# Dispatch transfers of a mixture of experts issued one at a time, four images instead of five ahead of the experts, and spare rows and gates moved out of the MLP stage

## The chip, the cores and the metric

The kernel runs on one NeuronCore of one Trainium2 chip. The metric is the device time of one execution in microseconds. TensorE is called PE, VectorE DVE, ScalarE ACT, GpSimd POOL and SyncE SP, as in the profile.

## The reference, cut to what matters

Eight images of 1024 tokens with 128 channels go through a convolution, an attention block with an MLP, and a mixture of experts. The first two are left out here. The MLP and the experts compute

```python
h2 = layer_norm(x, norm2_g, norm2_b)
x  = x + gelu(h2 @ W1.T + b1) @ W2.T + b2            # 8192 tokens, 128 -> 512 -> 128
flat = layer_norm(x).reshape(-1, 128)
probs = softmax(flat @ router_w.T)                    # 8 experts
topk_probs, topk_idx = top_k(probs, 2)
gates = topk_probs / (sum(topk_probs) + 1e-9)
y = (silu(flat @ w1[e].T) * (flat @ w3[e].T)) @ w2[e].T   # for the two chosen experts e, 128 -> 341 -> 128
out = x + gates[0] * y[0] + gates[1] * y[1]
```

## The kernel before

The program is a row of blocks (`nc.Block()`), each with one instruction stream per engine; a block ends when all its streams have ended. The change touches two of them, called here the MLP block (code from L1335 on) and the expert block (from L1792 on). Around them lie the convolution and attention before, and the last block, which weighs the experts' rows with the gates and adds them.

**The MLP block** works on 16 chunks of 512 tokens (two chunks are one image) in steps -3 to 18. A chunk is normalised by POOL (`norm`, L1570, four instructions of 128 tokens, into one of two buffers `ht`), turned, multiplied up and down on PE, gelu on ACT. POOL normalises the first 8 chunks ahead of everything else. Three steps after an image's second chunk the image is routed: ACT writes its normalised rows into one of NX = 4 buffers `hx` (`rows`, L1518), PE turns them and multiplies with the router, DVE picks two experts (`top`), counts ranks on PE, and writes the destination of each row into `didx` (`spot`, L1675). Image 7 is routed in step 17 and spotted in step 18.

**Dispatch.** A row goes to its place in the table `xs` in HBM, sorted by expert, with an indirect DMA that POOL issues (`dispatch`, L1240): 16 of them an image, 8 tiles of 128 tokens times two experts, 128 rows of 520 bytes each. In the MLP block POOL does this for images 0 to FIRST-1, FIRST = 5, without a wait between two of them, and after each pair of dispatches it does one `norm` of the remaining 8 chunks. Images 4 to 7 reuse the buffers of images 0 to 3: `rows`, `top` and `spot` of image b wait until all 16 dispatches of image b-4 have landed.

**End of the MLP block.** DVE makes the table of slots (`table`: which 128 rows of `xs` each slot takes, and of which expert), fills `spare` with zero rows, and computes the gates from `ex`, for which ACT does an exponential. SP writes `spare` to the end of `xs` and behind the rows of each expert (L1342, L1346: one transfer and eight).

**The expert block** runs 136 slots. SP loads 128 rows of `xs` for each slot (L1807), eight slots ahead. PE turns them (L1846), three slots ahead of the slot that it finishes, and multiplies (L1857 to L1874); ACT writes the result into one of 16 buffers `yt` (L1910); POOL scatters it into `mixed` by indirect DMA (L1814). The buffer of slot n comes free when the scatter six later has been issued and this one has landed. POOL also dispatches what remains: LEAD = 4 dispatches first, then one ahead of each scatter. The first SURE slots hold only rows of the first FIRST images; before the load of slot SURE SP waits for all dispatches of all images and all spare rows:

```python
SURE = FIRST * BT * 2 - (EXPERTS - 1)          # 16 * FIRST - 7
for n in range(SLOTS):
    if n == SURE:
        all_dispatched(BATCH)
        sp.wait_ge(filled, 16 * (EXPERTS + 1))
```

Of the kernel before, what the change touches and what calls it, by code (L numbers as in the profile page):

```python
# [9 lines left out]
ALU = mybir.AluOpType  # L10
ACT = mybir.ActivationFunctionType
# [34 lines left out]

FIRST = 5
SEGS = 3 * EXPERTS + 1  # L50
C_SEG = C_SPARE + EXPERTS
C_SEGC = C_SEG + 9 * SEGS
# [65 lines left out]
def conv_attn_moe(nc, x, w_red, b_red, w_tap, b_tap, n1g, n1b, wq, wkv, wproj, bproj,  # L118
# [4 lines left out]
    with ExitStack() as ctx:  # L123
        def sb(name, shape, dt=F32, scope=ctx):
            return scope.enter_context(nc.sbuf_tensor(name, shape, dt))
# [4 lines left out]
        def sem(name, scope=ctx):  # L130
            return scope.enter_context(nc.semaphore(name))
# [173 lines left out]
        with ExitStack() as ph:  # L305
# [37 lines left out]
            def w(eng, name, count):  # L343

                if not isinstance(count, int) or count > 0:
                    eng.wait_ge(S[name], count)
# [888 lines left out]
        dispatched = [sem(f"dispatched{r}") for r in range(NX)]  # L1235
        filled = sem("filled")

        def dispatch(pool, b, j, k):

            pool.indirect_dma_start(xs, bass.IndirectOffsetOnAxis(didx[b % NX][:, j, k:k + 1], 0),  # L1240
                                    hx[b % NX][:, j, :], None).then_inc(dispatched[b % NX], 16)
# [5 lines left out]
        with ExitStack() as ph:  # L1247
# [22 lines left out]
            dsum = sb("dsum", [P, BT, 2], scope=ph)  # L1270
            upper = sb("upper", [P, P], BF16, scope=ph)
            ones = sb("ones", [P, P], BF16, scope=ph)
            tail = sb("tail", [P, EXPERTS], mybir.dt.int32, scope=ph)
            count = sb("count", [EXPERTS, 2], scope=ph)
            whole = sb("whole", [EXPERTS, 2], mybir.dt.int32, scope=ph)
            tiles = sb("tiles", [EXPERTS, 3], scope=ph)
# [3 lines left out]
            inside = sb("inside", [SEGS, COLS], scope=ph)  # L1280
            where = sb("where", [SEGS, P], scope=ph)
            base_f = sb("base_f", [P, COLS], scope=ph)
            rsum = sb("rsum", [P, TILES], scope=ph)
            S = {name: sem("m_" + name, ph) for name in
                 ("ht_ready", "ht_turned", "h_full", "h_low", "up", "gelu", "down", "t1", "stats", "fold", "hx_ready",
                  "names", "x_turned", "hc_ready", "logit", "top", "chosen", "ranked", "spot", "placed_", "counted", "chain",
                  "spare_ready", "tail_ready", "set_up", "over", "expd", "w2_loaded", "w_turned", "w_out", "w_low",
                  "tiles_ready", "segs", "inside_ready", "table")}
            FOLD, TOP, SPOT = 16, 6, 3
            STEP0, STEPS = -3, CHUNKS + 3  # L1290

            raw2 = res[:, 0:22, :].rearrange("p k c -> p (k c)")[:, 0:EXPERTS * HID].rearrange("p (e h) -> p e h", h=HID)
            RAW2_TILES = 22
            ex = res[:, 40:44, :].rearrange("p k c -> p (k c)").rearrange("p (t e) -> p t e", e=EXPERTS)
            spare = res[:, 44:53, :].rearrange("p k c -> p (k c)")[:, 0:EXPERTS * ROW].rearrange("p (e c) -> p e c", c=ROW)

# [36 lines left out]
            with nc.Block() as block:  # L1335
                @block.sync
                def _(sp):

                    w(sp, "ht_ready", (RAW2_TILES + CT - 1) // CT)
                    sp.dma_start(raw2, w2.rearrange("e c h -> c e h")).then_inc(S["w2_loaded"], 16)  # L1340
                    w(sp, "spare_ready", 1)
                    sp.dma_start(xs[EMPTY:EMPTY + EXPERTS * P, :].rearrange("(e p) c -> p e c", p=P), spare[:, :, :]).then_inc(filled, 16)  # L1342
                    w(sp, "tail_ready", 1)
                    for e in range(EXPERTS):
                        a = sp.value_load(tail[0:1, e:e + 1], min_val=0, max_val=EMPTY - P)
                        sp.dma_start(xs[bass.ds(a, P), :], spare[:, e, :]).then_inc(filled, 16)  # L1346

                @block.tensor
                def _(pe):
# [134 lines left out]
                def _(act):  # L1484
# [67 lines left out]
                            rows(2 * fold_of[n] + 1)  # L1552
                    act.preload_act_table(ACT.Exp)
                    w(act, "over", 1)
                    act.activation(ex[:, :, :], ex[:, :, :], ACT.Exp).then_inc(S["expd"], 1)

                @block.gpsimd
                def _(pool):
                    def weights_low(g):
                        _, dst, low = groups[g]  # L1560
                        w(pool, "w_out", g + 1)
                        pool.tensor_tensor(low, WHOLES[g % len(WHOLES)], dst.bitcast(F32), ALU.subtract).then_inc(S["w_low"], 1)

                    AHEAD = 8

                    def norm(m, j):
                        if j == 0:
                            w(pool, "ht_turned", m - 1)
                        t = m * CT + j
                        ins = pool.tensor_scalar(ht[m % 2][:, j, :], res[:, t, :], sc_c2[:, t:t + 1], sc_d2[:, t:t + 1], ALU.mult, ALU.add)  # L1570
                        if j == CT - 1:
                            ins.then_inc(S["ht_ready"], 1)

                    for m in range(AHEAD):
                        for j in range(CT):
                            norm(m, j)
                        for g in W_STEPS[m - 3] if m - 3 < 3 else []:
                            if g < 2 * EXPERTS:
                                weights_low(g)
                    for b in range(FIRST):  # L1580
                        w(pool, "hx_ready", 2 * b + 2)
                        w(pool, "names", b + 1)
                        w(pool, "placed_", b + 1)
                        for j in range(BT):
                            for k in range(2):
                                dispatch(pool, b, j, k)
                            m = AHEAD + 2 * b + j // CT
                            if m < CHUNKS:
                                norm(m, j % CT)

                @block.vector
                def _(dve):
# [116 lines left out]
                        chain[0] += 1  # L1709
                        dve.wait_ge(S["chain"], chain[0])  # L1710

                    def each(v, k):
                        return v.rearrange("p (t a) -> p t a", a=1).to_broadcast([P, TILES, k])

                    def table():

                        dve.drain()
                        dve.sem_inc(S["chosen"], 1)
                        w(dve, "counted", 1)
                        dve.tensor_tensor(tail[:, :], count_out, cst[:, C_PLACE:C_PLACE + EXPERTS], ALU.add).then_inc(S["tail_ready"], 1)  # L1720

                        dve.tensor_scalar(count[:, 0:1], tiles_out[:, 0:1], 1.0 / P, -0.5 + 0.5 / P, ALU.mult, ALU.add)
                        link(dve.tensor_scalar(count[:, 1:2], tiles_out[:, 1:2], 1.0 / P, (P - 1.0) / P - 0.5 + 0.5 / P, ALU.mult, ALU.add))
# [14 lines left out]
                        dve.tensor_copy(expert_f[:, :], expert_out)  # L1738
                        dve.tensor_copy(expert[:, :], expert_out)

                    for n in range(STEP0, STEPS - 1):
                        step(n)
                    table()
                    step(STEPS - 1)
                    dve.memset(spare[:, :, 0:P], 0.0)
                    dve.memset(spare[:, :, P + 1:ROW], -1.0)
                    dve.tensor_copy(spare[:, :, P], cst[:, C_SPARE:C_SPARE + EXPERTS])

                    dve.tensor_tensor(ex[:, :, :], best[:, :, :], best[:, :, 0:1].to_broadcast([P, TILES, EXPERTS]),
                                      ALU.subtract).then_inc(S["over"], 1)  # L1750
                    dve.drain()
                    dve.sem_inc(S["spare_ready"], 1)
                    w(dve, "expd", 1)
                    link(dve.tensor_reduce(rsum[:, :], ex[:, :, :], AX.X, ALU.add))
                    link(dve.scalar_tensor_tensor(rsum[:, :], rsum[:, :], 1e-9, ex[:, :, 0], ALU.mult, ALU.add))
                    link(dve.tensor_tensor(rsum[:, :], rsum[:, :], ex[:, :, 1], ALU.add))
                    link(dve.reciprocal(rsum[:, :], rsum[:, :]))
                    dve.tensor_tensor(gates[:, :, :], ex[:, :, 0:2], each(rsum[:, :], 2), ALU.mult)
                    dve.drain()


# [3 lines left out]
        with ExitStack() as ph:  # L1765
# [7 lines left out]
            hm = [sb(f"hm{r}", [P, HIDP], scope=ph) for r in range(2)]  # L1773
            hmt = [sb(f"hmt{r}", [P, len(HT), P], scope=ph) for r in range(2)]
            yt = [sb(f"yt{r}", [P, P], scope=ph) for r in range(RY)]
            S = {name: sem("e_" + name, ph) for name in
                 ("x_turned", "x_high", "x_low", "h1", "h3", "silu", "h_ready", "h_turned", "ht_ready", "y", "y_ready", "y_free",
                  "place_picked")}
            loaded = [sem(f"xg_loaded{r}", ph) for r in range(R)]
            scattered = [sem(f"scattered{r}", ph) for r in range(RY)]  # L1780
            xb, hb, yb = banks[0], banks[1], banks[2:4]
# [10 lines left out]
            with nc.Block() as block:  # L1792
                @block.sync
                def _(sp):
                    def all_dispatched(images):
                        for r in range(min(NX, images)):
                            sp.wait_ge(dispatched[r], 16 * 2 * BT * len(range(r, images, NX)))

                    all_dispatched(FIRST)
# [4 lines that stand above are left out]
                        w(sp, "x_turned", n - R)  # L1804
                        w(sp, "place_picked", n - R)
                        a = sp.value_load(base[0:1, n:n + 1], min_val=0, max_val=EMPTY + (EXPERTS - 1) * P)
                        sp.dma_start(xg[n % R][:, :], xs[bass.ds(a, P), :]).then_inc(loaded[n % R], 16)  # L1807

                @block.gpsimd
                def _(pool):  # L1810
# [7 lines left out]
                            pool.sem_inc(S["y_free"], 1)  # L1818

                    pool.sem_inc(S["y_free"], RY)  # L1820
                    LEAD = 4
                    for d in remaining[:LEAD]:
                        dispatch(pool, *d)
                    for n in range(SLOTS):
# [88 lines left out]
                def _(dve):  # L1913
# [17 lines left out]
                    for n in range(-3, SLOTS):  # L1931
# [6 lines left out]
                        if n >= 0:  # L1938
# [2 lines left out]
                            dve.scalar_tensor_tensor(sidx[n % RY][:, :], xg[n % R][:, P + 1:ROW], expert_f[:, n:n + 1], xg[n % R][:, P:P + 1],  # L1941
                                                     ALU.is_equal, ALU.add).then_inc(S["place_picked"], 1)

# [78 lines left out]
```

## Time and profile before

| | us |
|---|---|
| median of 3 runs | 972.05 (971.03 to 973.27) |
| the profiled execution | 974.97 |
| its span, first to last instruction | 973.2 |
| PE busy in the span | 772.9 (79%) |
| DVE busy | 626.5 (64%) |
| POOL busy | 489.8 (50%) |
| ACT busy | 430.4 (44%) |
| dispatches, POOL, 128 of them | 124.6 busy |
| scatters, POOL, 136 of them | 130.2 busy |

The profile is of one execution. A busy share is an average over stages that have different limits; the rows further down go stage by stage. On POOL the duration of an indirect DMA is the issuing of it; the transfer lands later.

### The profile page before, as it was taken

How to read it: one execution, taken by the hardware profiler on the slowest of the kernel's cores; microseconds unless marked ns; L12 is line 12 of the kernel's file. 1: busy time of each engine (PE TensorE's matmuls, PEld its weight loads, DVE VectorE, ACT ScalarE, POOL GpSimd, SP SyncE). 2: the span in 40 equal slices, each digit the busy share in tenths (PEclk: the TensorE clock that was granted, in tenths of full speed). 3: DMA queues.
4: the chain of work that ended last, by engine and by line, in shares of the span. 5: the costliest groups of instructions: out<-in, count | busy, mean ns of one | idle time of the engine just before them, and what ended most of it. 6: DMA issues, size and time to landing. Idle time of an engine off the chain costs nothing. (4 is left out here: it accounts for less than half of the span.)

```text
span 973.2 us, 20217 instructions
## 1 busy us (share of the span) xinstructions
PE 772.9 (79%) x5351; PEld 657.9 (68%) x5351; DVE 626.5 (64%) x2116; ACT 430.4 (44%) x1152; POOL 489.8 (50%) x566
## 2 busy tenths in 40 slices
PE   2689888657988889679988886189999999999700
PEld 1233333246888888668877775189999999999700
DVE  3488988765777777604754635457777777777557
ACT  2233233046666666266544533134444444444334
POOL 0112112045677778664488871057777754444435
PEclk9999999968999999869997978579999999999955
DMA  5100100040000000001011110123333322222169
GB/s 147 43 23 23 43 0 0 1 116 1 1 1 2 1 1 2 1 1 58 26 45 48 45 52 10 44 73 89 86 86 89 87 73 66 67 67 67 45 210 308
DMA packets 59894, 52.26 MB, mean 54 GB/s; under 512 B 9532, under 2 KB 53140, under 8 KB 59796
## 3 DMA queue, kind: packets, MB, share of 16 engines
q1 hardware_dynamic: 40640, 29.14, 10.6%
q0 software_dynamic: 8448, 17.45, 5.3%
q10 hardware_dynamic: 10708, 4.47, 1.7%
q8 instruction: 48, 0.79, 0.3%
q14 instruction: 50, 0.41, 0.1%
HBM read 28.34 MB, written 22.69 MB: 52 GB/s over the span
## 5 line engine op out<-in xcount | busy, mean ns | idle before, releaser
L1814 POOL DMA_INDIRECT mixed<-yt,sidx x136 | 130.2, 958 | 99.8 <-ACT yt L1910 73.3
L1240 POOL DMA_INDIRECT xs<-hx,didx x128 | 124.6, 974 | 92.7 <-POOLq L1335 44.7
L1874 PE MATMUL bank<-w2T,hmt 128*128 (+1 forms) x816 | 113.5, 275 | 0.0
L597 DVE TENSOR_TENSOR res<-bank,norm 128x512 f32<-128x512 f32 x144 | 95.2, 685 | 25.1 <-PE bank L427 23.3
L1923 DVE TENSOR_TENSOR hm<-bank,sl 128x342 f32<-128x342 f32 x136 | 70.0, 515 | 49.8 <-ACT sl L1899 45.2
L1874 PEld LDWEIGHTS bank<-w2T,hmt 128*128 128x128 f32 (+1 forms) x816 | 101.7, 191 | 0.3 <-issue 0.2
L1910 ACT ACTIVATE yt<-bank 128x128 f32<-128x128 f32 x136 | 37.8, 278 | 138.1 <-PE bank L1874 138.1
L496 POOL TENSOR_TENSOR redu<-redu_full,redu 32x512 fp32r<-32x512 f32 x16 | 20.2, 1276 | 147.5 <-ACT redu L470 147.5
L427 PE MATMUL bank<-redu,w_taps 128*128 128x512 f32 x144 | 64.6, 489 | 14.6 <-DVE res L597 13.6
L427 PEld LDWEIGHTS bank<-redu,w_taps 128*128 128x128 f32 x144 | 25.5, 195 | 73.9 <-DVE res L597 44.9
L1899 ACT ACTIVATE sl<-bank 128x342 f32<-128x342 f32 x136 | 62.3, 458 | 20.4 <-PE bank L1859 2.1
L1917 DVE TENSOR_TENSOR xl<-bank,xh 128x128 fp32r<-128x128 f32 x136 | 39.7, 292 | 46.6 <-ACT xh L1894 46.6
L1865 PE MATMUL bank<-cst,hm 128*128 128x128 f32 (+1 forms) x408 | 67.2, 274 | 0.3 <-DVE hmt L1929 0.3
L1423 PE MATMUL bank<-downT,mgv 128*128 128x128 f32 x512 | 64.9, 288 | 0.0
L1423 PEld LDWEIGHTS bank<-downT,mgv 128*128 128x128 f32 x512 | 62.6, 203 | 0.1
L1021 POOL TENSOR_SCALAR sm<-sm,linv 128x192 f32<-128x192 f32 x64 | 48.8, 781 | 19.7 <-DVE linv L1148 19.7
L1865 PEld LDWEIGHTS bank<-cst,hm 128*128 128x128 f32 (+1 forms) x408 | 55.2, 146 | 2.8 <-issue 0.4
L1928 DVE COPY hmt<-bank 128x256 f32<-128x256 f32 x136 | 56.5, 415 | 0.6 <-PE bank L1865 0.6
L1857 PE MATMUL bank<-w1H,xh 128*128 x136 | 55.5, 408 | 0.0
L391 PE MATMUL bank<-res 128*32 128x512 f32 x384 | 52.9, 624 | 0.8 <-DVE res L597 0.8
L1846 PE MATMUL bank<-cst,xg 128*128 128x128 f32 x136 | 38.1, 280 | 18.0 <-DMA xg<-xs 18.0
L1503 ACT ACTIVATE mgv<-bank,col 128x512 f32<-128x512 f32 x64 | 43.7, 689 | 14.9 <-PE bank L1408 14.4
(302 smaller groups left out, 2085.3 us busy)
## 6 DMA issues: line engine op xcount, KB each, us to landing
xg<-xs SPq DMA_DIRECT2D x136, 65.0 KB
y<-mixed SPq DMA_DIRECT2D x16, 512.0 KB, 5.0
stage<-in_x SPq DMA_DIRECT2D x8, 512.0 KB, 3.9
out<-tok ACTq DMA_DIRECT2D x16, 256.0 KB, 5.0
mixed<-yt,sidx POOLq DMA_INDIRECT x136
xs<-hx,didx POOLq DMA_INDIRECT x128, 2.3
res<-in_L_ffn_w SPq DMA_DIRECT2D x1, 1364.0 KB, 6.5
raw<-in_L_ffn_w SPq DMA_DIRECT2D x8, 128.0 KB
```

The source lines that it names most:

```text
L391: ins = pe.matmul(convb[h][rows, :], sel[:, t, rows], prod[t], start=(r == 0), stop=(r == NR - 1), skip_group_check=True)
L427: pe.matmul(tapb[g % TB][:, :], w_taps[:, t * P:(t + 1) * P], redu[s][g // TAPS][:, :], start=True, stop=True).then_inc(S["taps"], 1)
L597: dve.tensor_tensor(prod[t].rearrange("p (h w) -> p h w", w=SIDE), tapb[g % TB][:, :].rearrange("p (h w) -> p h w", w=SIDE), norm[s][:, 16 ...
L1240: pool.indirect_dma_start(xs, bass.IndirectOffsetOnAxis(didx[b % NX][:, j, k:k + 1], 0), hx[b % NX][:, j, :], None).then_inc(dispatched[b ...
L1423: ins = pe.matmul(downb[:, c], gv[n % 2][:, k, c], downT[:, k, :], start=(k == 0), stop=(k == UPS - 1))
L1814: pool.indirect_dma_start(mixed, bass.IndirectOffsetOnAxis(sidx[n % RY][:, :], 0), yt[n % RY][:, :], None).then_inc(scattered[n % RY], 16)
L1857: pe.matmul(o, xh[r][:, :], wh[:, a], start=True, stop=False)
L1865: ins = pe.transpose(hb[0:m, k * P:(k + 1) * P], hm[n % 2][:, a:a + m], ident)
L1874: ins = pe.matmul(yb[n % 2][:, 0:P], hmt[n % 2][0:m, k, :], w2T[0:m, c], start=(k == 0), stop=(k == len(HT) - 1))
L1899: act.activation(sl[n % 2][:, :], h1b[n % 2][:, 0:HIDP], ACT.Silu).then_inc(S["silu"], 1)
L1923: dve.tensor_tensor(hm[n % 2][:, :], h3b[n % 2][:, 0:HIDP], sl[n % 2][:, :], ALU.mult).then_inc(S["h_ready"], 1)
L1928: dve.tensor_copy(hmt[n % 2][:, 0:2, :], hb[:, 0:2 * P].rearrange("p (k c) -> p k c", c=P))
```

## The change

In the MLP block POOL waits, before each dispatch but the first of an image, until the one before it has landed. FIRST becomes 4, so SURE becomes 57 and 64 dispatches remain for the expert block, of which LEAD = 12 come first. POOL does two `norm` after each pair of dispatches, so that the 8 chunks are spread over two images instead of four. DVE fills `spare` before step 17, and makes the table between steps 17 and 18, as before, with the subtraction for the exponential behind it. SP issues the nine transfers of spare rows in the expert block, behind the loads of slots 8 to 15. The five operations for the gates come at the end of DVE's stream in the expert block.

```diff
-FIRST = 5
+FIRST = 4
...
-                    w(sp, "spare_ready", 1)
-                    sp.dma_start(xs[EMPTY:EMPTY + EXPERTS * P, :].rearrange("(e p) c -> p e c", p=P), spare[:, :, :]).then_inc(filled, 16)
-                    w(sp, "tail_ready", 1)
-                    for e in range(EXPERTS):
-                        a = sp.value_load(tail[0:1, e:e + 1], min_val=0, max_val=EMPTY - P)
-                        sp.dma_start(xs[bass.ds(a, P), :], spare[:, e, :]).then_inc(filled, 16)
...
                         for j in range(BT):
                             for k in range(2):
+
+                                if j + k:
+                                    pool.wait_ge(dispatched[b % NX], 16 * (2 * BT * (b // NX) + 2 * j + k))
                                 dispatch(pool, b, j, k)
-                            m = AHEAD + 2 * b + j // CT
+
+                            m = AHEAD + 4 * b + j // 2
                             if m < CHUNKS:
-                                norm(m, j % CT)
+                                norm(m, j % 2 * 2)
+                                norm(m, j % 2 * 2 + 1)
...
-                    for n in range(STEP0, STEPS - 1):
+                    for n in range(STEP0, STEPS - 2):
                         step(n)
-                    table()
-                    step(STEPS - 1)
+
+                    w(dve, "ht_ready", CHUNKS)
                     dve.memset(spare[:, :, 0:P], 0.0)
                     dve.memset(spare[:, :, P + 1:ROW], -1.0)
                     dve.tensor_copy(spare[:, :, P], cst[:, C_SPARE:C_SPARE + EXPERTS])
+                    step(STEPS - 2)
+                    table()
                     dve.tensor_tensor(ex[:, :, :], best[:, :, :], best[:, :, 0:1].to_broadcast([P, TILES, EXPERTS]),
                                       ALU.subtract).then_inc(S["over"], 1)
-                    dve.drain()
-                    dve.sem_inc(S["spare_ready"], 1)
-                    w(dve, "expd", 1)
...
+                    step(STEPS - 1)
                     dve.drain()
...
                         sp.dma_start(xg[n % R][:, :], xs[bass.ds(a, P), :]).then_inc(loaded[n % R], 16)
+                        if n == R:
+                            sp.dma_start(xs[EMPTY:EMPTY + EXPERTS * P, :].rearrange("(e p) c -> p e c", p=P), spare[:, :, :]).then_inc(filled, 16)
+                        if n in range(R, R + EXPERTS):
+                            a = sp.value_load(tail[0:1, n - R:n - R + 1], min_val=0, max_val=EMPTY - P)
+                            sp.dma_start(xs[bass.ds(a, P), :], spare[:, n - R, :]).then_inc(filled, 16)
...
-                    LEAD = 4
+                    LEAD = 12
...
+                    dve.tensor_reduce(rsum[:, :], ex[:, :, :], AX.X, ALU.add).then_inc(S["gate"], 1)
...
+                    dve.drain()
```

## Rows read from the trace of the kernel before

**Rows 1.** Windows: each engine's busy time by stretch, PE's granted clock, DMA share.

```profile
core 0: us, PE busy (x) PEld busy (x) DVE busy (x) ACT busy (x) POOL busy (x), PEclk, DMA share, GB/s
472.00:567.00 95.00, 77.50 (x540) 69.01 (x539) 50.51 (x274) 47.79 (x94) 78.08 (x96) 0.93 0.14 45
600.00:631.00 31.00, 9.15 (x61) 8.00 (x61) 11.52 (x64) 6.48 (x14) 0.00 (x0) 0.50 0.11 32
634.00:644.00 10.00, 8.39 (x34) 7.54 (x34) 3.63 (x11) 2.48 (x7) 2.88 (x4) 0.54 0.31 75
644.00:919.00 275.00, 274.72 (x2139) 272.04 (x2138) 195.16 (x670) 120.40 (x400) 169.24 (x177) 1.00 0.27 75
```

**Rows 2.** Waits, 440 to 650 us: total, times, longest.

```profile
POOL xs L1240 <- POOLq L1335: 44.7, 1, 44.7
...
PE bank L1414 <- POOL mht L1570: 17.5, 7, 4.1
```

**Rows 3.** Timeline, first dispatches: start, duration, engine, line, tiles, idle before and releaser.

```profile
471.35 0.17 DVE L1675 CAST didx<-dsum 128x16 uint32<-128x16 f32 x1
...
472.52 1.20 POOL L1240 DMA_INDIRECT xs<-hx,didx  x1 [13.92 <-DVE didx L1675]
```

**Rows 4.** Line 1240, the dispatches.

```profile
DMA to landing us min/median/max: 2.3/2.3/3.4
```

**Rows 5.** Timeline late in the expert block, where POOL waits for each slot.

```profile
851.66 0.28 ACT L1910 ACTIVATE yt<-bank 128x128 f32<-128x128 f32 x1 [1.01 <-PE bank L1874]
...
852.69 0.96 POOL L1814 DMA_INDIRECT mixed<-yt,sidx  x1 [1.10 <-ACT yt L1910]
```

**Rows 6.** Timeline of POOL, last norm and last dispatch of the MLP block.

```profile
566.49 0.45 POOL L1570 TENSOR_SCALAR mht<-res,sc_c,sc_d 128x128 f32<-128x128 f32 x1
...
586.09 0.96 POOL L1240 DMA_INDIRECT xs<-hx,didx  x1 [0.30 <-issue]
```

**Rows 7.** Timeline, end of the MLP block: rows of images 6 and 7, table, spot, subtraction.

```profile
584.83 3.19 ACT L1518 ACTIVATE hx<-tok,mshift,mrstd 128x128 f32<-128x128 f32 x8 [1.29 <-DVE mshift L1617]
...
599.76 3.19 ACT L1518 ACTIVATE hx<-tok,mshift,mrstd 128x128 f32<-128x128 f32 x8 [4.23 <-DVE mshift L1617]
...
616.98 0.30 DVE L1739 CAST expert<-bank 128x144 int32<-128x144 f32 x1
...
618.35 0.17 DVE L1675 CAST didx<-dsum 128x16 uint32<-128x16 f32 x1
...
619.59 0.68 DVE L1749 TENSOR_TENSOR res<-best 128x512 f32<-128x512 f32 x1
```

**Rows 8.** Timeline of SP, 600 to 645 us.

```profile
620.35 0.39 SPq L1342 DMA_DIRECT2D xs<-res  x1
621.80 8.84 SPq L1346 DMA_DIRECT2D xs<-res  x8
631.90 8.24 SPq L1807 DMA_DIRECT2D xg<-xs  x8
```

**Rows 9.** Line 1335, the MLP block's end: durations in ns, first and last start.

```profile
L1335 POOLq DRAIN  x1: 21722/21722/21722, 571.9 to 571.9; - x1
...
L1335 SPq EVENT_SEMAPHORE  x1: 17/17/17, 631.0 to 631.0; - x1
```

**Rows 10.** Timeline, start of the expert block.

```profile
631.79 0.96 POOL L1240 DMA_INDIRECT xs<-hx,didx  x1 [44.74 <-POOLq L1335]
...
633.82 0.47 PE L1846 MATMUL bank<-cst,xg 128*128 128x128 f32 x1 [16.41 <-DMA xg<-xs]
...
644.02 0.27 PE L1846 MATMUL bank<-cst,xg 128*128 128x128 f32 x1
```

**Rows 11.** Timeline in the expert block: last dispatch, and the turn of slot 57.

```profile
752.59 0.96 POOL L1240 DMA_INDIRECT xs<-hx,didx  x1 [0.30 <-issue]
...
752.89 0.28 PE L1846 MATMUL bank<-cst,xg 128*128 128x128 f32 x1
```

**Rows 12.** Timeline, end of the expert block.

```profile
918.62 0.34 DVE L1941 SCALAR_TENSOR_TENSOR sidx<-xg,expert_f 128x1 uint32<-128x1 f32 x2
...
932.08 1.28 SPq L1960 DMA_DIRECT2D y<-mixed  x3
```

More of the change, by code:

```diff
@@ L1236, in conv_attn_moe @@
         filled = sem("filled")
+        tail = sb("tail", [P, EXPERTS], mybir.dt.int32)
+        ex = res[:, 40:44, :].rearrange("p k c -> p (k c)").rearrange("p (t e) -> p t e", e=EXPERTS)
+        spare = res[:, 44:53, :].rearrange("p k c -> p (k c)")[:, 0:EXPERTS * ROW].rearrange("p (e c) -> p e c", c=ROW)
         def dispatch(pool, b, j, k):
@@ L1272, in conv_attn_moe @@
             ones = sb("ones", [P, P], BF16, scope=ph)
-            tail = sb("tail", [P, EXPERTS], mybir.dt.int32, scope=ph)
             count = sb("count", [EXPERTS, 2], scope=ph)
@@ L1282, in conv_attn_moe @@
             base_f = sb("base_f", [P, COLS], scope=ph)
-            rsum = sb("rsum", [P, TILES], scope=ph)
             S = {name: sem("m_" + name, ph) for name in
@@ L1286, in conv_attn_moe @@
                   "names", "x_turned", "hc_ready", "logit", "top", "chosen", "ranked", "spot", "placed_", "counted", "chain",
-                  "spare_ready", "tail_ready", "set_up", "over", "expd", "w2_loaded", "w_turned", "w_out", "w_low",
+                  "set_up", "over", "w2_loaded", "w_turned", "w_out", "w_low",
                   "tiles_ready", "segs", "inside_ready", "table")}
@@ L1293, in conv_attn_moe @@
             RAW2_TILES = 22
-            ex = res[:, 40:44, :].rearrange("p k c -> p (k c)").rearrange("p (t e) -> p t e", e=EXPERTS)
-            spare = res[:, 44:53, :].rearrange("p k c -> p (k c)")[:, 0:EXPERTS * ROW].rearrange("p (e c) -> p e c", c=ROW)
             groups = [([(raw[0:m, e, k, :], m, P, a) for k, (a, m) in enumerate(HTP)],
@@ L1554, in _ @@
                     w(act, "over", 1)
-                    act.activation(ex[:, :, :], ex[:, :, :], ACT.Exp).then_inc(S["expd"], 1)
+                    act.activation(ex[:, :, :], ex[:, :, :], ACT.Exp)
                 @block.gpsimd
@@ L1710, in link @@
                         dve.wait_ge(S["chain"], chain[0])
-                    def each(v, k):
-                        return v.rearrange("p (t a) -> p t a", a=1).to_broadcast([P, TILES, k])
                     def table():
@@ L1719, in table @@
                         w(dve, "counted", 1)
-                        dve.tensor_tensor(tail[:, :], count_out, cst[:, C_PLACE:C_PLACE + EXPERTS], ALU.add).then_inc(S["tail_ready"], 1)
+                        dve.tensor_tensor(tail[:, :], count_out, cst[:, C_PLACE:C_PLACE + EXPERTS], ALU.add)
                         dve.tensor_scalar(count[:, 0:1], tiles_out[:, 0:1], 1.0 / P, -0.5 + 0.5 / P, ALU.mult, ALU.add)
@@ L1747, in _ @@
                     dve.tensor_copy(spare[:, :, P], cst[:, C_SPARE:C_SPARE + EXPERTS])
+                    step(STEPS - 2)
+                    table()
                     dve.tensor_tensor(ex[:, :, :], best[:, :, :], best[:, :, 0:1].to_broadcast([P, TILES, EXPERTS]),
                                       ALU.subtract).then_inc(S["over"], 1)
-                    dve.drain()
-                    dve.sem_inc(S["spare_ready"], 1)
-                    w(dve, "expd", 1)
[L1754 to L1758, printed above, removed]
+                    step(STEPS - 1)
                     dve.drain()
@@ L1775, in conv_attn_moe @@
             yt = [sb(f"yt{r}", [P, P], scope=ph) for r in range(RY)]
+            rsum = sb("rsum", [P, TILES], scope=ph)
             S = {name: sem("e_" + name, ph) for name in
                  ("x_turned", "x_high", "x_low", "h1", "h3", "silu", "h_ready", "h_turned", "ht_ready", "y", "y_ready", "y_free",
-                  "place_picked")}
+                  "place_picked", "gate")}
             loaded = [sem(f"xg_loaded{r}", ph) for r in range(R)]
@@ L1942, in _ @@
                                                      ALU.is_equal, ALU.add).then_inc(S["place_picked"], 1)
+                    dve.tensor_reduce(rsum[:, :], ex[:, :, :], AX.X, ALU.add).then_inc(S["gate"], 1)
+                    w(dve, "gate", 0)
+                    dve.scalar_tensor_tensor(rsum[:, :], rsum[:, :], 1e-9, ex[:, :, 0], ALU.mult, ALU.add).then_inc(S["gate"], 1)
+                    w(dve, "gate", 1)
+                    dve.tensor_tensor(rsum[:, :], rsum[:, :], ex[:, :, 1], ALU.add).then_inc(S["gate"], 1)
+                    w(dve, "gate", 2)
+                    dve.reciprocal(rsum[:, :], rsum[:, :]).then_inc(S["gate"], 1)
+                    w(dve, "gate", 3)
+                    dve.tensor_tensor(gates[:, :, :], ex[:, :, 0:2],
+                                      rsum[:, :].rearrange("p (t a) -> p t a", a=1).to_broadcast([P, TILES, 2]), ALU.mult)
+                    dve.drain()
         with ExitStack() as ph:
```

## The prediction

> **What bounds the kernel now.** I read first the windows by stage, then in each stage the wait that ends last, then the POOL and SP timelines beside it. From 472 to 567 us POOL is busy for 78 of 95 us, with dispatches and norms in turn, and PE for 77.5 at a granted clock of 0.93 [rows 1]; PE's own wait there is for the norms, 17.5 us in seven pieces [rows 2], so POOL's queue sets the pace of the chunks. From 600 to 631 PE is busy for 9 of 31 us at a granted clock of 0.50, the 1.2 GHz level of 2.4 [rows 1]: this is one chain, the rows of image 7 on ACT (599.76), routing, table (ends 616.98 + 0.30 = 617.28), spot (ends 618.35 + 0.17 = 618.52), subtraction [rows 7], then SP's nine transfers of spare rows, the last issued at 630.64 [rows 8], and the block ends at 631.0 [rows 9]. POOL waits 44.7 us for that end [rows 2]. From 644 to 919 PE is busy for 274.7 of 275 us at full clock [rows 1]: the expert block is PE's, and POOL, at 169 us, has room. A slot takes (752.89 - 644.02) / 53 = 2.054 us, since the turn at 644.02 is slot 4's and the one at 752.89 slot 57's [rows 10, 11].
>
> The sum is made on the profiled execution: 974.97 us, of which 973.2 are the span and 1.8 lie around it. It stands 2.9 us above the median of the runs, 972.05, a constant that I leave in place: the change of the sum is added to the median. A difference of 0.2%, 2 us, is what can be told from none.
>
> **The wait between two dispatches.** Today a dispatch takes 0.96 us and the next starts 0.30 later [rows 6], 1.26 in all. With the wait, the next starts when the last has landed and POOL has woken. Landing comes 2.3 us after the start (median and minimum; maximum 3.4) [rows 4]. I take 2.35, near the median. Waking is seen where POOL has nothing queued: ACT's result is ready at 851.66 + 0.28 = 851.94, the scatter starts at 852.69, 0.75 us later [rows 5]; for the first dispatch it was 472.52 - 471.52 = 1.00 [rows 3]. I take 0.75, from the row that repeats for every slot. One waited dispatch costs 2.35 + 0.75 = 3.10 us. Bounds: below, 2.3 with waking free and 2.60 with the 0.30 of the queue; above, 3.4 + 1.00 = 4.40.
>
> Queued behind the waiting dispatch on POOL are the two norms of the pair and every later dispatch. The norms (2 of 0.45, [rows 6]) fit into the landing time: 0.96 + 2 x 0.5 is under 2.35. A chunk is normalised every 4 x 3.10 = 12.4 us. The last of them: the 16th dispatch of image 1 starts at 472.52 + 30 x 3.10 + 2.1 = 567.6 (2.1 is a dispatch and two norms with their gaps, between two images, where there is no wait), its norms end at 569.6; today at 566.94 [rows 6]. So the double norms only hold PE's pace, and the 17.5 us of waits stay.
>
> Who waits for the dispatches themselves: ACT's rows of image 4 + b, which need the buffer of image b. Landings of the last dispatch of image 1, 2, 3: 472.52 + 30 x 3.10 + 2.1 + 2.35 = 570; 472.52 + 45 x 3.10 + 4.2 + 2.35 = 618.6; 472.52 + 60 x 3.10 + 4.2 + 1.26 + 2.35 = **666.3**. Today the rows of image 6 are written at 584.83, of image 7 at 599.76 [rows 7]. Both now wait on POOL. Between the two lie 14.9 us of other work, so that image 7 could go at 618.6 + 15 = 634: image 3's landing at 666.3 ends last.
>
> From there the chain of today follows: rows to end of table 617.28 - 599.76 = 17.5, subtraction 0.68, spot 618.52 - 617.28 = 1.24, and the way from the last instruction to the block's end as today (631.0 - 630.64) 0.36 [rows 7 to 9], 19.8 in all. POOL's drain ended at 571.9 + 21.7 = 593.6, 6.6 after its last dispatch [rows 6, 9]; in the new kernel 672, covered. The block ends at 666.3 + 19.8 = 686.1, **55.1 us later**. In this the moved spare rows are in: without the waits the block would end 19.8 instead of 31.2 after the rows of image 7, 11.4 us earlier. The filling of spare goes into DVE's wait for the rows of image 7 and costs nothing; without that cover it would be about 1 us.
>
> By the Trainium skill (DMA: Bandwidth & Descriptors, "Anatomy of one DMA — SWDGE (gpsimd) path") a transfer from POOL's queue takes 2.0 us plus its bytes over 436e3, most of it the receipt of the write, and the sequencer's share is about 50 ns. For 66,560 bytes that is an estimate of 2.15 us, all told; the trace has 2.3 to landing, close, but 0.75 more for waking in place of 0.05. By the page's 2.15 the block would end at 629.
>
> **Four images ahead, 64 dispatches in the expert block.** POOL starts 0.8 us after the block begins (631.79) [rows 10], and its instructions follow at 1.26 as today [rows 11]. The last dispatch has 12 + 2 x 51 = 114 before it (12 of LEAD, then 51 pairs with a scatter): it starts, in today's times, at 631.79 + 114 x 1.26 = 775.4 and lands at 777.7. Only then does SP load slot 57 (SURE; today 73, and the last dispatch starts at 752.59 [rows 11], some 30 us before slot 73 is needed). SP takes 0.9 from its release to the issue and PE turns 1.92 after that, as at the block's start (631.0, 631.90, 633.82) [rows 8 to 10]: 780.5. PE needs slot 57 at 752.89 [rows 11]. **PE stands 27.6 us.** POOL's backlog also holds buffers of yt, but it ends before the stall does and is inside it. After the stall the clock climbs again: at the start, at 0.54 [rows 1], four turns took 644.02 - 633.82 = 10.2 us in place of 8.2 [rows 10], so **2.0 us** more. Bounds of this part: 24 (SP and PE woken at once, no clock lost) to 32.
>
> **Moved without a price.** The nine transfers on SP: 0.39 and 8.84 / 8 = 1.1 each [rows 8], next to a load of about 1.03 (8.24 / 8) for slots 8 to 15, so 2.1 a slot beside PE's 2.05, covered by loads eight slots ahead; 1 us if not. The five gate operations, some 2 us on DVE, come after its last sidx at 918.96; the next block begins at 932.08 [rows 12].
>
> **Sum.** 55.1 + 27.6 + 2.0 = 84.7: 1059.7 for a profiled execution, and 972.05 + 84.7 = **1057** for the median.
>
> **Rivals.**
> 1. *Waking is hidden*, and a waited dispatch costs 2.3 to 2.6. Each 0.1 us is 60 x 0.1 = 6 us of the block's end: 1009 to 1027. For it: in a queue only 0.30 passes. Against it: rows 5 and 3, where the queue is empty, as it would be here. The page named above speaks for it, with 1000.
> 2. *The stall at slot 57 doesn't come*, because POOL's work in the expert block overlaps more than today: 1057 - 29.6 = 1027. Against it: dispatches and scatters follow each other at 1.26 without a break today, and DMA engines are at 0.27 [rows 1].
> 3. *Landing is late* when a dispatch goes alone, as for the 3.4 [rows 4]: 4.40 a dispatch, 78 us more, 1135.
> 4. *Faster than before*: a transfer alone in its queue lands and wakes POOL so early that image 3 isn't waited for. The place is ACT's wait for image 7. PE's 17.5 us and the 11.4 of SP's transfers would go, and some 5 us in which PE's clock was below full (0.93 in 95 us, [rows 1]), against 29.6 in the expert block: 968. It decides where the block ends 29.6 us earlier, at 601.4, that is image 3 landed by 581.6, which is a waited dispatch under 1.7 us. Against it: no dispatch landed in less than 2.3.
>
> **How the numbers follow.** Forecast 0.70 (its own range 1040 to 1080: a waited dispatch of 2.8 to 3.4), rival 1 0.13, rival 2 0.08, rival 3 0.05 (from 1085 up), rival 4 0.04. The range 1022 to 1085 holds the forecast, rival 2 and the upper part of rival 1. Faster by over 0.2%: 0.03, most of rival 4; within 0.2%: 0.02; slower 0.95.
>
> **What would show it.** Dispatches on POOL about 3.1 us apart in the MLP block (1.26: the wait does nothing; 2.3 to 2.6: rival 1); ACT's rows of image 7 at 666, released by a dispatch; the block's end at 686, 20 us behind; in the expert block POOL's last dispatch 144 us after the first, and PE standing 28 us before the turn of slot 57, released by the load, at the lower clock level after it. I am wrong if ACT's rows of image 7 wait for DVE as today, or if the gap before slot 57 is missing.

## The result and the profile after

The changed kernel takes 1032.88 us (median of 8 runs, 1031.27 to 1034.81); the kernel before, beside it, 972.67. The ratio is 1.0622, 95% interval 1.0608 to 1.0636: 60 us slower. The sign, and both places of the loss, were forecast; the size, +85 at 1057, was not: 24 us of the sum did not come.

The span grew from 973.2 to 1032.2, by 59.0. It is read at two block ends. First the windows of the kernel after (columns as in [rows 1]).

```profile
472.00:567.00 95.00, 79.05 (x570) 70.17 (x568) 51.22 (x276) 50.18 (x99) 49.47 (x68) 0.93 0.08 26
600.00:641.00 41.00, 12.30 (x68) 11.80 (x68) 9.93 (x63) 5.00 (x13) 14.36 (x15) 0.54 0.08 27
641.00:661.00 20.00, 9.15 (x61) 8.01 (x61) 7.60 (x53) 6.63 (x15) 0.00 (x0) 0.50 0.00 0
674.00:779.00 105.00, 105.00 (x818) 104.01 (x817) 74.07 (x256) 46.04 (x153) 79.58 (x84) 1.00 0.35 96
779.00:811.00 32.00, 3.37 (x26) 3.01 (x24) 2.58 (x9) 1.18 (x4) 23.85 (x25) 0.58 0.17 55
```

Two stretches are new: 600 to 641, where PE is busy 12 of 41 us and POOL issues dispatches one by one, and 779 to 811, where PE is busy 3 of 32 us in the middle of the expert block. The timeline of the kernel after says what each waits for (the answer to [rows 3, 6, 7, 10, 11]).

```profile
473.15 1.20 POOL L1244 DMA_INDIRECT xs<-hx,didx  x1 [13.95 <-DVE didx L1674]
...
484.46 1.01 POOL L1244 DMA_INDIRECT xs<-hx,didx  x1 [0.67 <-DMA xs<-hx,didx]
487.05 0.96 POOL L1244 DMA_INDIRECT xs<-hx,didx  x1 [1.58 <-DMA xs<-hx,didx]
...
598.74 0.96 POOL L1244 DMA_INDIRECT xs<-hx,didx  x1 [0.30 <-issue]
...
637.86 0.96 POOL L1244 DMA_INDIRECT xs<-hx,didx  x1 [1.89 <-DMA xs<-hx,didx]
640.65 3.18 ACT L1512 ACTIVATE hx<-tok,mshift,mrstd 128x128 f32<-128x128 f32 x8 [25.53 <-DMA xs<-hx,didx]
...
661.48 0.96 POOL L1244 DMA_INDIRECT xs<-hx,didx  x1 [22.66 <-POOLq L1335]
...
779.70 0.28 PE L1843 MATMUL bank<-cst,xg 128*128 128x128 f32 x1
...
805.43 0.96 POOL L1244 DMA_INDIRECT xs<-hx,didx  x1 [0.30 <-issue]
...
810.56 0.47 PE L1843 MATMUL bank<-cst,xg 128*128 128x128 f32 x1 [28.63 <-DMA xg<-xs]
...
814.68 0.29 PE L1843 MATMUL bank<-cst,xg 128*128 128x128 f32 x1
```

The first dispatch starts at 473.15. Image 3's dispatches run from 598.74 to 637.86, 15 waited steps of 2.61 us. ACT's rows of image 7 begin when the last has landed, at 640.65, after 25.5 us of waiting for it; before, they waited for DVE and came at 599.76 [rows 7]. The last dispatch of the expert block starts at 805.43, and PE turns slot 57 at 810.56, after 28.6 us. The waits of the kernel after in 440 to 680 us (as [rows 2]):

```profile
ACT hx L1512 <- DMA xs<-hx,didx: 58.9, 3, 25.5
...
PE bank L1408 <- POOL mht L1564: 9.2, 6, 2.6
```

And the block's end (as [rows 9]):

```profile
L1335 POOLq DRAIN  x1: 6492/6492/6492, 637.6 to 637.6; - x1
...
L1335 SPq EVENT_SEMAPHORE  x1: 17/17/17, 660.7 to 660.7; - x1
```

The account: block end 660.7 - 631.0 = 29.7; from it to the turn of slot 57, 810.56 - 660.7 = 149.9 against 752.89 - 631.0 = 121.9, 28.0 (PE's own wait is 28.6, and the first slots came about 1 us sooner); the next turn 4.1 us on in place of 2.05, 2.1. That is 59.8 of 59.0; the rest ran 0.8 shorter.

### The profile page after: what moved, and what is told of

Its sections match the earlier page's. It is cut to its first block and busy times, and to the rows that moved or that the text cites. A ratio compares the mean times of both kernels' runs of the same rounds, so it can differ in the third digit from the quotient of the medians.

```text
span 1032.2 us, 20216 instructions
## 1 busy us (share of the span) xinstructions
PE 772.2 (75%) x5351; PEld 657.7 (64%) x5351; DVE 625.6 (61%) x2116; ACT 431.0 (42%) x1152; POOL 488.2 (47%) x566
## 5 line engine op out<-in xcount | busy, mean ns | idle before, releaser
L1369 PE MATMUL bank<-cst,hx 128*128 128x128 f32 x64 | 13.1, 342 | 59.8 <-ACT hx L1512 57.6
L1862 PEld LDWEIGHTS bank<-cst,hm 128*128 128x128 f32 (+1 forms) x408 | 55.1, 146 | 2.9 <-issue 0.4
```

The costliest lines, as they stand in the source:

```text
L1862: ins = pe.transpose(hb[0:m, k * P:(k + 1) * P], hm[n % 2][:, a:a + m], ident)
```

## The experiments

In the edits below `after` is the changed kernel. Ratios are to the kernel before, run beside each.

**e1: `after` without the waits.**

```diff
-                                if j + k:
-                                    pool.wait_ge(dispatched[b % NX], 16 * (2 * BT * (b // NX) + 2 * j + k))
```

> The changed kernel without the waits for landing; four images, LEAD 12 and the moves stay. My theory (two separate costs): dispatches 1.26 apart, image 3 lands near 570, so ACT's rows of image 7 wait for DVE again and come at about 577 (599.8 before, less PE's 17.5 us of waits for norms and about 5 us of lower clock); the MLP block ends near 597 in place of 660.7; PE still stands about 28 us before slot 57. Together 1033 - 64 = 969, within 1% of the kernel before. Rival (the stall at slot 57 is a consequence of the late MLP block or of its transfers): it goes with the waits, and the time is about 939.

Ratio 0.9953 (0.9935 to 0.9971). The end of its MLP block (line 1335, as [rows 9]), and from its timeline the turns of slots 56 and 57:

```profile
L1335 SPq EVENT_SEMAPHORE  x1: 17/17/17, 599.2 to 599.2; - x1
```

```profile
717.08 0.28 PE L1841 MATMUL bank<-cst,xg 128*128 128x128 f32 x1
749.41 0.48 PE L1841 MATMUL bank<-cst,xg 128*128 128x128 f32 x1 [30.12 <-DMA xg<-xs]
```

Its first dispatch:

```profile
476.82 1.20 POOL L1244 DMA_INDIRECT xs<-hx,didx  x1 [13.94 <-DVE didx L1672]
```

The runs reach their first dispatch at different times, so the stage is counted from there. To the block's end it is 599.2 - 476.82 = 122.4 us, and 660.7 - 473.15 = 187.6 in `after`. The waits cost 65.2 us of MLP block (the ratios say the same, 0.067 of 972.67), and the stand at slot 57, the time in which PE stands idle, stays without them: two separate costs. Everything else in the change is worth more than the stand costs, so that this version is 0.5% faster than before.

**e2: e1 with five images again.**

```diff
-FIRST = 4
+FIRST = 5
...
-                    LEAD = 12
+                    LEAD = 4
```

> The changed kernel without the waits, and with five images and LEAD 4 as before; the moves and the two norms per pair stay. My theory: the MLP block ends near 597 (POOL ends its dispatches near 590, its drain near 596), nothing stands in the expert block: 972.7 - 34 = 939. Rival (POOL's five images now end last in the MLP block, because its norms come earlier): the block ends 10 us later, 949. Rival (the double norms give PE nothing): 961, as in the next run.

Ratio 0.9653 (0.9630 to 0.9675), as my theory had it. The block ends at 600.3, and its last engine is POOL: its drain runs to 578.3 + 21.8 = 600.1, while ACT was done at 596.8. So the first rival has a part of 3 us. Against e1, five images in place of four are worth 3.0%, 29 us. Line 1335 of e2:

```profile
L1335 POOLq DRAIN  x1: 21829/21829/21829, 578.3 to 578.3; - x1
...
L1335 SPq EVENT_SEMAPHORE  x1: 17/17/17, 600.3 to 600.3; - x1
```

**e3: the moves alone** (e2 with one norm per pair, as before).

```diff
-                            m = AHEAD + 4 * b + j // 2
+                            m = AHEAD + 2 * b + j // CT
                             if m < CHUNKS:
-                                norm(m, j % 2 * 2)
-                                norm(m, j % 2 * 2 + 1)
+                                norm(m, j % CT)
```

> The kernel before with the moved spare rows and gates alone: five images, LEAD 4, no waits, one norm per pair. My theory: the MLP block ends 19.8 us after the rows of image 7 in place of 31.2: 11.4 us less, 961. Rival (SP's nine transfers delay the loads of slots 8 to 15 and give it back): 968 to 972, with PE waiting for xg between slots 9 and 20.

Ratio 0.9901 (0.9885 to 0.9918), 9.7 us. Between e3 and e2 lie the double norms: 2.5% more. Its first dispatch, and its block's end:

```profile
475.82 1.20 POOL L1244 DMA_INDIRECT xs<-hx,didx  x1 [13.95 <-DVE didx L1671]
```

```profile
L1335 SPq EVENT_SEMAPHORE  x1: 17/17/17, 622.9 to 622.9; - x1
```

**e5: `after` with five images, the waits kept** (the edit of e2 on `after`).

> The changed kernel with the waits kept and five images and LEAD 4 as before. My theory: image 4 adds 15 waited dispatches, POOL's last one in the MLP block starts 41 us after image 3's, and POOL's drain ends the block near 685 in place of 660.7 (24 later); no stand before slot 57 or 73 in the expert block (30.6 less): 1033 - 6 = 1027. Rival (the stand of 28.6 us came from the waits): it stays, and the time is 1057.

Ratio 1.0593 (1.0564 to 1.0622), 57.9 us, between forecast (54) and `after` (60). The turns of slots 56 and 57 are 2.04 us apart: the stand is gone with the waits in place, so it comes with FIRST = 4 and not from the waits. In its place the fifth image's waited dispatches hold the MLP block to 690.3; POOL's drain is again the last to end (its timeline, and line 1335 of e5).

```profile
808.37 0.27 PE L1843 MATMUL bank<-cst,xg 128*128 128x128 f32 x1
810.41 0.27 PE L1843 MATMUL bank<-cst,xg 128*128 128x128 f32 x1
```

```profile
L1335 POOLq DRAIN  x1: 7801/7801/7801, 682.3 to 682.3; - x1
...
L1335 SPq EVENT_SEMAPHORE  x1: 17/17/17, 690.3 to 690.3; - x1
```

In e2 and e5 LEAD went back to 4 together with FIRST; no run parts the two.

**Why a waited dispatch takes 2.6 us and not 3.1.** Four runs asked this. The wake is here the time from the last signal that a DMA awaits to the DMA's start.

**e4: a second wait, long satisfied, behind the wait for landing.**

```diff
                                     pool.wait_ge(dispatched[b % NX], 16 * (2 * BT * (b // NX) + 2 * j + k))
+                                    w(pool, "placed_", b + 1)
```

> The changed kernel with a second wait, long satisfied, between the wait for the landing and each dispatch. Theory A (a single wait is taken by the indirect DMA itself, which is prepared while it waits; with two, the preparation comes after the first): a waited dispatch takes about 0.5 us more, 3.05 in place of 2.57, image 3 lands 60 x 0.48 = 29 us later, 1062. Theory B (waking is quick after a DMA's semaphore and slow after an engine's): 2.57 as before, 1033.

Ratio 1.0619 (1.0595 to 1.0642), that of `after`: no cost. Theory A as stated was refuted, and B not yet. Timeline of e4:

```profile
481.04 1.01 POOL L1244 DMA_INDIRECT xs<-hx,didx  x1 [0.76 <-DMA xs<-hx,didx]
483.76 0.96 POOL L1244 DMA_INDIRECT xs<-hx,didx  x1 [1.71 <-DMA xs<-hx,didx]
```

**e6: e2 with one wait ahead of a scatter.**

```diff
-                        w(pool, "place_picked", n)
                         w(pool, "y_ready", n)
...
                             w(act, "y_free", n)
+                            w(act, "place_picked", n)
```

> As e2, but the scatter waits for y alone; the wait for the row numbers goes to ACT ahead of its copy into yt. It asks why a scatter starts 0.75 us after its signal and a dispatch 0.27 after its own. Theory B (a DMA's semaphore wakes POOL quickly, an engine's slowly): still 0.75 from the end of ACT's copy. Theory C (the number of waits ahead of a scatter): about 0.27. The time is that of e2 by both, within 0.3%.

Timeline of e6, the answer to [rows 5]:

```profile
790.57 0.28 ACT L1905 ACTIVATE yt<-bank 128x128 f32<-128x128 f32 x1 [1.31 <-DVE sidx L1936]
791.12 0.96 POOL L1808 DMA_INDIRECT mixed<-yt,sidx  x1 [1.15 <-ACT yt L1905]
```

The scatter starts 791.12 - 790.85 = 0.27 after an engine's signal, where it was 0.75. Theory B falls, C holds here. The expected time was missed: 0.9750 (0.9732 to 0.9768), 1% over e2. ACT's copy now waits for DVE's row numbers, and slots are 2.12 us apart in the mean in place of 2.05.

**e7: e2 with each scatter also waiting, last, for the landing of the one before.**

```diff
                         w(pool, "place_picked", n)
                         w(pool, "y_ready", n)
+                        if n >= 1:
+                            pool.wait_ge(scattered[(n - 1) % RY], 16 * ((n - 1) // RY + 1))
```

> As e2, but each scatter also waits, last, for the landing of the one before. Theory B (quick after a DMA's semaphore): scatters 2.28 + 0.27 = 2.55 apart, the expert block 136 x 0.5 = 68 us longer less the slack of POOL, near 1005. Theory D (a scatter needs 0.75 whoever wakes it, its tile and index being fresh): 3.03 apart, near 1070.

Ratio 1.1255 (1.1234 to 1.1276), slower than both numbers, since landings vary: most scatters come 3.0 apart, some 3.8 and more, 3.20 in the mean. Its timeline, and its landings:

```profile
935.15 0.96 POOL L1811 DMA_INDIRECT mixed<-yt,sidx  x1 [2.04 <-DMA mixed<-yt,sidx]
938.17 0.96 POOL L1811 DMA_INDIRECT mixed<-yt,sidx  x1 [2.06 <-DMA mixed<-yt,sidx]
```

```profile
DMA to landing us min/median/max: 2.2/2.2/6.4
```

3.02 less 2.2 is about 0.8: a DMA's signal, too, can be followed by the long wake. So it isn't who signals. D's reason, a fresh tile, fell with e6, where the tile is as fresh. What is left is the place of the late wait: in these traces an indirect DMA carries one wait itself, and further waits stand in an instruction of their own ahead of it. By the semaphores in the instructions' records, the DMA of e4 carries the wait for the landing, written first, and in the scatter of the kernel before an instruction of its own awaits `y`.

**e9: the two waits of e4 in the other order.**

```diff
-                                    pool.wait_ge(dispatched[b % NX], 16 * (2 * BT * (b // NX) + 2 * j + k))
                                     w(pool, "placed_", b + 1)
+                                    pool.wait_ge(dispatched[b % NX], 16 * (2 * BT * (b // NX) + 2 * j + k))
```

> The two waits of e4 in the other order: first the one that is long satisfied, then the one for the landing. In e4's trace the dispatch itself carries the first of them and the other is an instruction of its own ahead of it; in the scatter, 0.75 us behind its signal, the signal is awaited by an instruction of its own. Theory E (0.27 where the late signal is awaited by the DMA instruction itself, 0.75 where by an instruction ahead of it): dispatches about 2.28 + 0.75 = 3.05 apart, image 3 lands about 29 us later than in the changed kernel, ratio 1.09. Rival (a dispatch wakes quickly and a scatter slowly, whatever the order): 2.6 apart, ratio 1.062.

Ratio 1.0922 (1.0897 to 1.0947), Theory E's number. The wait instructions on POOL in e9, line 1583 being the wait for landing, and its timeline:

```profile
L1583 POOLq EVENT_SEMAPHORE  x60: 17/17/17, 478.5 to 671.7; - x60
```

```profile
483.98 1.01 POOL L1244 DMA_INDIRECT xs<-hx,didx  x1 [2.88 <-DMA xs<-hx,didx]
487.08 0.96 POOL L1244 DMA_INDIRECT xs<-hx,didx  x1 [2.09 <-DMA xs<-hx,didx]
...
672.43 0.96 POOL L1244 DMA_INDIRECT xs<-hx,didx  x1 [2.15 <-DMA xs<-hx,didx]
```

3.10 apart, against 2.72 in the rows of e4, with the same two waits; the median of the 60 waited steps is 3.08 in e9 and 2.60 in e4. The last wait for a landing is over at 671.7, and its dispatch starts 0.7 us later. Shown, then: the order of two waits is worth 0.5 us a dispatch and 60 dispatches make it 30 us. What POOL does in the 0.5 us is open.

**e8, e10, e11: a version that beats both.** e8 is e2 with three norms for two pairs of dispatches.

```diff
-                            m = AHEAD + 4 * b + j // 2
-                            if m < CHUNKS:
-                                norm(m, j % 2 * 2)
-                                norm(m, j % 2 * 2 + 1)
+                            pair = BT * b + j
+                            for q in range(3 * pair // 2, 3 * (pair + 1) // 2):
+                                if AHEAD + q // CT < CHUNKS:
+                                    norm(AHEAD + q // CT, q % CT)
```

> As e2, but three norms for two pairs of dispatches in place of four. In e2 POOL's drain ends the MLP block at 600.2, 3.4 us after ACT, and POOL stood 4.2 us in norms that waited for PE. My theory: POOL's last dispatch comes 3 to 4 us earlier and the block ends with DVE and ACT: 3 us less than e2. Rival (the norms now reach PE later and PE waits): no gain, or up to 3 us more than e2.

0.9633 (0.9619 to 0.9647). Then e2 and e8 again on one chip, as e10 and e11:

> e2 again, on the chip of the next one: 0.965 of the kernel before.

> e8 again, beside e2: by the profiles its MLP block ends about 4 us earlier after the first dispatch, so 0.961 to 0.963, 2 to 4 us less than e2. Rival (PE or the clock gives it back): the same as e2 within 0.15%.

e10 has 0.9663 (0.9645 to 0.9681), e11 0.9644 (0.9623 to 0.9664). The block ends 2.6 us earlier in e11's profile (line 1335, first e10's row, then e11's), though its first dispatch came 0.7 later; in the times (medians 943.06 and 940.87) the intervals overlap, and a gain of 0.2% isn't settled. That the block ends with ACT held in e11 and not in e8, where POOL's drain still ended 0.8 us after ACT.

```profile
L1335 SPq EVENT_SEMAPHORE  x1: 17/17/17, 600.5 to 600.5; - x1
```

```profile
L1335 SPq EVENT_SEMAPHORE  x1: 17/17/17, 597.9 to 597.9; - x1
```

Either is about 3.5% faster than the kernel before.

## Why the prediction was right, and where it was mis-sized

The measured 1032.88 lies in the stated range of 1022 to 1085 and below the 1040 to 1080 that the forecast gave itself. The path and both places of the loss were forecast; the price of a waited dispatch was that of rival 1, which had a chance of 0.13.

*The wait between two dispatches.* The mechanism held step by step: dispatches one by one, ACT's rows of images 6 and 7 waiting for them (image 5's too, 8.9 us), then the old chain, 660.7 - 640.65 = 20.05 to the block's end (19.8 forecast). The term mis-sized is the waking: "I take 0.75, from the row that repeats for every slot." Waited dispatches measured 2.6 in place of 3.10, so image 7 went at 640.65 and not 666.3, and the block ended 29.7 us later and not 55.1. [Rows 5] was a true row of another form: there the late signal is awaited by an instruction ahead of the DMA. Rival 1 was right in its rate, 2.6, and named the wrong doubt against itself: the queue is empty in [rows 5] and between waited dispatches alike, and the place of the late wait is what differs. Its 1027 is 6 us short: at 2.60 flat ACT's rows of image 7 would have come at 666.3 - 30 = 636.3, and they came 4.3 later, since the first dispatch started 0.6 later and some landings were late (1.89 of idle time ahead of the dispatch at 637.86, where 1.6 is usual). Rival 3 fell: the median waited step is 2.57 us in `after`, the longest 3.62.

The Trainium skill (DMA: Bandwidth & Descriptors, "Anatomy of one DMA — SWDGE (gpsimd) path") gives about 50 ns for the sequencer and a fit, by which 2.15 us is an estimate for these 66,560 bytes. That is near the 2.3 to landing of [rows 4]. From start to start `after` shows 2.6 and e9 3.1: neither the small wake nor the large one is in that figure.

*"The double norms only hold PE's pace."* Not quite, by the same error: a chunk came every 4 x 2.57 = 10.3 us, and PE's waits for norms fell from 17.5 to 9.2 us. Without the landing waits the double norms are worth 2.5% (e2 against e3).

*Four images ahead.* Forecast 27.6 for the stand and 2.0 for the clock after it, measured 28.0 and 2.1; the last dispatch started 143.95 us after the first (143.6 forecast). e1 has the stand without the waits, and e2 and e5 lose it with FIRST = 5: it belongs to the four images, with the LEAD of 12 that came with them not tested apart. Rival 2 is refuted.

*The moves.* Forecast 11.4, measured 9.7 in e3 (8 to 11 by its interval). From the first dispatch to the block's end e3 takes 622.9 - 475.82 = 147.1 us, against 631.0 - 472.52 = 158.5 before: 11.4 less, as forecast. No run shows where the other 1.7 us went. In the profile of `after` the nine transfers stand between the loads of slots 8 to 15 and PE shows no wait for them.

*Rival 4* had its condition right: without the wait the time was forecast at 968, and e1 has 0.9953, that is 968 of 972.7.

## What to carry to other kernels

Before a wait is put between two transfers, multiply what one wait adds by how many stand in a row, and find who reuses the buffers: here 60 waits of 1.3 us each were paid by an engine that only wanted its buffer back. When work is shifted to a later stage, count the later stage's queue up to the first consumer that waits for all of it, not over the whole stage: POOL had 106 us to spare in the expert block, and PE still stood 28. Take a wait's price from a row with the same form of wait. On POOL, as these kernels were built, put the wait that is satisfied last first in the code, so that the indirect DMA itself carries it.

## What the runs showed of the hardware

An indirect DMA on POOL starts 0.27 us after the signal that it awaits itself (scatter after ACT, e6; dispatches in `after` and e4 are 2.6 apart, which leaves about 0.3 over the 2.3 of [rows 4]), and about 0.75 after one that an instruction ahead of it awaits (the kernel before, e7, e9), whether an engine or a DMA signals. POOL's drain ends 5 to 7 us after its last indirect DMA (587.05 to 593.6 before; 638.8 to 644.1 after), and in e2 and e5 that drain ended the block. A scatter's landing has a median of 2.2 and a maximum of 6.4 us in e7.
